# A CIN kernel on eight cores: zero matmuls in the ramp, later gathers, a later weight piece

## The chip, the cores and the metric

One Trainium2 chip, eight cores. Each core takes 128 of the 1024 examples and runs the same program; nothing is exchanged between them. The metric is device time in microseconds (us) of the slowest core. Engines: TensorE (PE), VectorE (DVE), ScalarE (ACT), GpSimd (POOL), and SyncE (SP), which here issues transfers.

## The reference, cut to what matters

Each example has 39 fields, each looked up in its table as a row of 16 numbers. Three layers of a compressed interaction network follow, each with 128 maps, then a small network on top.

```python
# x0 = xk: (examples, 39, 16); w[l] as (39, fields of xk, 128)
for l in range(3):
    out = einsum('bid,bjd,ijs->bsd', x0, xk, w[l]) + bias[l][None, :, None]
    outs.append(out); xk = out
res = sum(concatenate(outs[1:], axis=1), axis=-1)   # maps of layers 1 and 2, summed over 16
# top: (dense 16 + 256) -> 512 -> 256 -> 1, with relu between
```

## The kernel before

**Tiles and groups.** A core's 128 examples x 16 numbers are 16 tiles of 8 examples, so a tile is 128 columns. Tiles come in seven groups of 1, 2, 1, 3, 3, 3 and 3 tiles (group 0 is tile 0, group 1 tiles 1 and 2, and so on). GpSimd fetches the table rows with 44 indirect DMAs, `gather(q)` (L364, issue at L367), 117 rows of 16 numbers each: 0 to 2 belong to group 0, 3 to 8 to group 1, 9 to 11 to group 2. Each adds to its group's semaphore `s_emb[g]`.

**Layer 0** of a group uses the symmetry of the pair products: VectorE multiplies rows by shifted rows (`pair_product`, L771, operation L786), TensorE contracts them with folded weights (`layer0`, L599, L607, into x_ps). Groups 0 and 1 get their shifted rows by matmuls with a selection matrix (`move`, L653, L666), from blocks of the gathered rows that VectorE (`blocks_out`, L768) and ScalarE (`block_out`, L447) write as emb_first. Later groups go through DRAM: SP's `store` (L317) and `load` (L327, L331). When a group's layer 0 is done, ScalarE writes x_hi (`x1_high`, L483) and VectorE x_lo (`x1_low`, L792), the two parts of a split in two fp32r terms.

**Layer 1** is the bulk. A tile has 10 chunks of 4 fields (the last of 3), and a chunk is three matmuls of 512 columns (`chunk`, L575; L595 w_hi by x_hi, L596 w_lo by x_hi, L597 w_hi by x_lo) into one of five banks of t_ps. ScalarE scales even chunks (L494), VectorE accumulates odd ones (L836), and GpSimd adds up the parts (`sum_parts`, L370). Layer 1's weights w1 come in five pieces of 8 fields (`load_w1` on SP, L292, L294, into p_sb), 512 KB each, the last 448. For each chunk ScalarE writes w_hi (`w1_high`, L439) and VectorE w_lo (`w1_low`, L799). Piece 2 feeds chunks 4 and 5. In tile 0, chunk c waits until w_lo of chunk c is there (`s_wlo`). For each tile `products` (L632) follows, and at the end layer 2 and the top network.

**What sets the order.** Each engine has its program written out. The class `Slots` (L104) places layer 0 of group g among the chunks of the group before it: FIRST_LAYER_SLOTS[g] is (start, step, to_mm); a pair product stands behind chunk start + step * q, its matmuls to_mm chunks behind it; x_hi follows one chunk after the last of them and x_lo two, but no later than the last chunk ahead of the group. Before tile 0 TensorE runs `move(0)`, `layer0(0)` in four steps, `turn_x0(0)` (L621); behind chunk 2 stands the first half of `move(1)`. `keep_warm` (L670, L673) multiplies a constant tile, `warm`, and nobody reads the result; `WARM` is 0 before, and one such matmul stands near the end (WARM_END).

On SP, piece 0 of w1 waits for layer 0's weights, pieces 1 and 2 for group 0's gathers, 3 and 4 for group 1's; the stores and loads of the later groups stand behind them.

Of the kernel before, what the change touches and what calls it, by code (L numbers as in the profile page):

```python
# [47 lines left out]
LAST = TILES - 1  # L48


WARM, WARM_PAIRS, WARM_END = 0, (0, 0, 0, 0), (1, 1)
LAST_SUMS = 6


# [24 lines left out]

FIRST_LAYER_SLOTS = (None, None, (0, 2, 3), (-8, 2, 4), (5, 3, 4), (0, 3, 6), (0, 3, 6))


def width(c):
# [47 lines left out]
def cin_kernel(nc, ids_f, table, select, dense_t, mask, fields, w0ab, b0, w1, b1, w2, b2,  # L133
# [5 lines left out]
    with ctx:  # L139
# [152 lines left out]
        def load_w1(engine, c):  # L292
            a, e = w1_piece(c)
            engine.dma_start(w1_raw[:, a * MAPS:e * MAPS].rearrange("p (i s) -> p i s", s=MAPS),  # L294
                             w1[:, a * MAPS:e * MAPS].rearrange("p (i s) -> p i s", s=MAPS)).then_inc(s_w1[c], 16)
# [5 lines left out]
        def _(sp):  # L301
# [32 lines left out]
            sp.wait_ge(s_w0, 16)  # L334
            load_w1(sp, 0)
            sp.wait_ge(s_emb[0], 16 * GATHER_C[0])
            for c in range(1, 3):
                load_w1(sp, c)
            sp.wait_ge(s_emb[1], 16 * GATHER_C[1])
            for c in range(3, CHUNKS // 2):  # L340
                load_w1(sp, c)
            for g in range(MOVED, 5):
                store(g)
# [19 lines left out]
        def _(pool):  # L363
# [38 lines left out]
                pool.tensor_tensor(x2_t[:, tile % 4, :], u[:, 0, :], u[:, 1, :], ALU.add).then_inc(s_x2, 1)  # L402

            pool.wait_ge(s_idx, 1)
            for q in range(GATHER_0[2]):
                gather(q)
            pool.wait_ge(s_mm0, STEP_0[1])
            gather(9)
            pool.wait_ge(s_t, 1)
            gather(10)  # L410
            pool.wait_ge(s_t, 2)
# [24 lines left out]
        def _(act):  # L436
# [94 lines left out]
            x0t_out(0)  # L531
            w1_high(2)
            w1_high(3)
            w1_high(4)
            w1_high(5)
            act.activation(b2_16[:, :], b2_col[:, :], ACT.Copy, scale=float(DIM)).then_inc(s_b2, 1)
            for tile in range(TILES):
                g = GROUP_OF[tile]
                for c in range(CHUNKS):
                    at, sg = CHUNKS * tile + c, (tile - FIRST[g]) * CHUNKS + c  # L540
                    for h, slots in SLOTS:
                        if at == slots.x1_high:
                            x1_high(h)
                    if at == 1:
                        block_out(1)
                    if at == 2:
                        rep_out(1)
                    if c in ACT_CHUNKS:
                        scale_chunk(tile, c)
                    if at in (2, 4):  # L550
                        w1_high(4 + at)
                        w1_high(5 + at)
                    for h, slots in SLOTS:
                        if at == slots.turned:
                            x0t_out(h)
                    if GROUP_TILES[g] == 1:
                        if sg < BATCH_T:
                            diagonal(g, sg)
                    elif sg % 2 == 1 and sg // 2 < BATCH_T:
                        diagonal(g, sg // 2)  # L560
                    if c == 4 and tile >= LAG:
                        p_out(tile - LAG)
# [11 lines left out]
        def _(pe):  # L574
# [143 lines left out]
                layer0(0, q)  # L718
            pe.wait_ge(s_const, 16 * 5)
            turn_x0(0)  # L720
            for tile in range(TILES):
                for c in range(CHUNKS):
                    at = CHUNKS * tile + c
                    chunk(tile, c)
                    if at == 2:
                        move(1, (None, 0, 1))
                    if at == 4:
                        move(1, (2, 3))
# [32 lines left out]
        def _(dve):  # L761
# [89 lines left out]
                dve.tensor_tensor(act_part[:, tile % 2, 0, :], dve_part[:, tile % 2, 0, :],  # L851
                                  dve_part[:, tile % 2, 1, :], ALU.add).then_inc(s_join, 1)

            dve.memset(warm[:, :], 1.0).then_inc(s_warm, 1)
            dve.wait_ge(s_ids, 16)
            dve.tensor_tensor(idx[:, :], ids_sb[:, 0, :], ids_sb[:, 1, :], ALU.add).then_inc(s_idx, 1)
            dve.memset(x0_t[:, :, :, FIELDS:COLS], 1.0).then_inc(s_set, 1)
# [8 lines left out]
            x1_low(0)  # L866
            w1_low(2)
            w1_low(3)
            w1_low(4)
            w1_low(5)  # L870
            blocks_out(1)
            for tile in range(TILES):
                for c in range(CHUNKS):
# [16 lines left out]
                    for h, slots in SLOTS:  # L890
                        for q in range(len(STEPS[h])):
                            if at == slots.pair[q]:
                                pair_product(h, q)
                    if 2 <= at <= 5:
                        w1_low(4 + at)
            dve.wait_ge(s_late, 16 * 8)
            for m in (1, 3, 5):
                top_out(m)
# [87 lines left out]
```

## Time and profile before

| | us |
| --- | --- |
| median of three runs | 191.87 (191.44 to 192.48) |
| the profiled execution | 192.64 |
| its span (slowest core, 3) | 190.4 |
| spans of the eight cores | 186.7 to 190.4 |
| TensorE busy | 172.7 (91% of the span) |
| VectorE, GpSimd, ScalarE busy | 142.6, 127.9, 126.4 |

Times in rows are from the start of the core's span. In a timeline a row is a run of like instructions: start, time covered, engine, line, operation, out<-in, shape and count; in brackets, how long the engine had been idle before the row and what released it. Matmuls overlap, so the distance from one start to the next is a matmul's price, not its duration. Busy shares are averages over the whole program; the first 25 us are the ramp, in which TensorE starts at about 10 us and then stops several times, and from there on it is nearly without gaps.

### The profile page before, as it was taken

To read this page: it belongs to the slowest core of one execution; us is meant where nothing else is said; L and a number is where in the kernel's file an instruction comes from. 1 tells how busy PE (TensorE), PEld (TensorE's weight loads), DVE (VectorE), ACT (ScalarE), POOL (GpSimd) and SP (SyncE) were. 2 spreads that over 40 slices of the span, in tenths; PEclk is the share of its full clock that TensorE was granted. 3 is DMA by queue.
4 is the path that set the end of the run, shared out by engine and by line. 5 is a ranking of instruction groups with operands and counts; after the bars stand their busy time and mean duration, and the time that the engine had idled before them with its cause. 6 is when DMAs were issued, how large, how long until landed. Compare 5 with 4: busy or idle time off the path is not lost.

```text
span 190.4 us, 2931 instructions; the slowest of 8 cores (186.7 to 190.4 us)
## 1 busy us (share of the span) xinstructions
PE 172.7 (91%) x808; PEld 138.6 (73%) x808; DVE 142.6 (75%) x410; ACT 126.4 (66%) x428; POOL 127.9 (67%) x135
## 2 busy tenths in 40 slices
PE   0075999999999799999979999999999999989995
PEld 0075788887777587777757777887777887868994
DVE  1225797987999788998769986999986987894001
ACT  0133776889677599756868776979767999872012
POOL 1784664788889898868784889999585919680000
PEclk9999699999999999999999999999999999999999
DMA  5581614137101499821550001700000000000000
GB/s 95 152 289 42 207 19 116 26 53 225 40 7 28 105 256 341 295 91 28 103 203 5 2 3 29 279 24 0 0 0 0 5 0 0 2 0 3 0 0 0
DMA packets 7419, 14.63 MB, mean 77 GB/s; under 512 B 2722, under 2 KB 5194, under 8 KB 7276
## 3 DMA queue, kind: packets, MB, share of 16 engines
q1 hardware_dynamic: 5866, 13.98, 24.6%
q0 software_dynamic: 1408, 0.34, 1.9%
q10 hardware_dynamic: 130, 0.14, 0.3%
q8 instruction: 6, 0.10, 0.2%
q14 instruction: 9, 0.07, 0.1%
HBM read 13.93 MB, written 0.52 MB: 76 GB/s over the span
## 4 chain that ended last, share of the span: by engine, by line
PE 55%; POOL 23%; DMA 11%; issue 6%; DVE 3%; SPq 1%; POOLq 0%; ACT 0%; DVEq 0%; ACTq 0%
POOL act_part L377 13%; PE t_ps L595 11%; PE t_ps L596 10%; PE t_ps L597 10%; POOL emb L367 8%; PE x_ps L607 8%; PE sh_ps L680 5%; DMA x_shift<-x_dram 4%; DMA w_raw<-w0ab 4%; PE p_ps L632 2%; PE t_ps L666 2%; DMA x_dram<-emb 2%; DVE dve_part L836 2%; DMA emb<-table,idx 1%; POOL x_t L402 1%
## 5 line engine op out<-in xcount | busy, mean ns | idle before, releaser
L494 ACT ACTIVATE act_part<-t_ps,x_t 128x128 f32<-128x128 f32 x320 | 91.9, 377 | 30.6 <-PE t_ps L597 26.3
L836 DVE SCALAR_TENSOR_TENSOR dve_part<-t_ps,x_t,dve_part 128x128 f32<-128x128 f32 x272 | 76.6, 342 | 10.2 <-PE t_ps L597 9.6
L595 PE MATMUL t_ps<-w_hi,x_hi 128*128 128x512 f32 (+1 forms) x160 | 75.5, 472 | 4.4 <-DVE x_lo L792 3.2
L377 POOL TENSOR_TENSOR act_part<-act_part 128x256 f32<-128x256 f32 (+1 forms) x67 | 65.7, 980 | 18.7 <-DVE act_part L847 5.8
L596 PE MATMUL t_ps<-w_lo,x_hi 128*128 128x512 f32 (+1 forms) x160 | 63.0, 394 | 0.0
L597 PE MATMUL t_ps<-w_hi,x_lo 128*128 128x512 f32 (+1 forms) x160 | 62.9, 393 | 0.0
L367 POOL DMA_INDIRECT emb<-table,idx x44 | 47.9, 1089 | 20.6 <-issue 10.3
L595 PEld LDWEIGHTS t_ps<-w_hi,x_hi 128*128 128x128 f32 x160 | 30.4, 190 | 14.7 <-DVE x_lo L792 2.1
L596 PEld LDWEIGHTS t_ps<-w_lo,x_hi 128*128 128x128 f32 x160 | 30.6, 191 | 9.0
L597 PEld LDWEIGHTS t_ps<-w_hi,x_lo 128*128 128x128 f32 x160 | 30.5, 191 | 6.6
L607 PE MATMUL x_ps<-pair,w_sum 117*128 117x384 f32 (+2 forms) x98 | 30.9, 420 | 0.0
L786 DVE TENSOR_TENSOR pair<-x_rep,x_shift 117x384 f32<-117x384 f32 (+1 forms) x31 | 25.1, 810 | 4.0 <-DMA x_shift<-x_dram 3.9
L475 ACT ACTIVATE x_diag<-x_t,mask_sb 128x120 f32<-128x120 f32 (+2 forms) x56 | 27.3, 503 | 0.9 <-issue 0.9
L607 PEld LDWEIGHTS x_ps<-pair,w_sum 117*128 117x128 f32 x98 | 17.3, 199 | 3.2 <-DVE pair L786 0.5
L666 PE MATMUL t_ps<-emb_first,sel 117*117 117x128 f32 (+1 forms) x18 | 4.3, 423 | 10.5 <-DVE emb_first L768 10.5
L666 PEld LDWEIGHTS t_ps<-emb_first,sel 117*117 117x117 f32 x18 | 3.9, 303 | 10.7 <-issue 10.5
L632 PE MATMUL p_ps<-x_diag,x_t 128*128 128x320 f32 x30 | 10.6, 436 | 0.7 <-POOL x_t L402 0.7
L815 DVE TENSOR_SCALAR hid<-x_ps,bt_col 128x128 f32<-128x128 f32 x1 | 0.4, 351 | 11.8 <-PE x_ps L691 11.8
L680 PEld LDWEIGHTS sh_ps<-p_sb,w_sb 128*128 128x128 f32 x78 | 8.9, 192 | 0.0
L680 PE MATMUL sh_ps<-p_sb,w_sb 128*128 128x128 f32 x78 | 8.9, 275 | 0.0
L402 POOL TENSOR_TENSOR x_t<-act_part 128x128 f32<-128x128 f32 x15 | 7.7, 511 | 1.2
L382 POOL TENSOR_TENSOR act_part<-act_part 128x512 f32<-128x512 f32 x5 | 6.5, 1292 | 2.4 <-ACT act_part L494 2.4
(68 smaller groups left out, 114.2 us busy)
## 6 DMA issues: line engine op xcount, KB each, us to landing
x_shift<-x_dram SPq DMA_DIRECT2D x4, 877.5 KB
w_sb<-L_rec_w SPq DMA_DIRECT2D x1, 2496.0 KB
p_sb<-L_rec_w SPq DMA_DIRECT2D x4, 512.0 KB
x_shift<-x_dram SPq DMA_DIRECT2D x4, 351.0 KB
wt_sb<-W_top SPq DMA_DIRECT2D x2, 512.0 KB
w_raw<-w0ab SPq DMA_DIRECT2D x1, 819.0 KB
emb<-table,idx POOLq DMA_INDIRECT x44
x_rep<-x_dram SPq DMA_DIRECT2D x4, 175.5 KB
```

The source lines that it names most:

```text
L367: pool.indirect_dma_start(emb[0:rows, q * DIM:(q + 1) * DIM], None, table, bass.IndirectOffsetOnAxis(ap=idx[0:rows, q:q + 1], axis=0)).the ...
L377: pool.tensor_tensor(u[:, to:to + count, :], u[:, to:to + count, :], u[:, of:of + count, :], ALU.add).then_inc(s_sum, 1)
L475: act.activation(x0_diag[:, g % 2, 0:t, :, batch], x0_t[:, g % 2, 0:t, :], ACT.Copy, scale=mask_sb[:, batch:batch + 1]).then_inc(s_diag, 1)
L494: ins = act.activation(act_part[:, tile % 2, PER * ACT_CHUNKS.index(c) + w, :], t_ps[:, (CHUNKS * tile + c) % BANKS, w * MAPS:(w + 1) * MAPS],
L595: pe.matmul(dst, hi, w1_hi[:, cols], start=True, stop=False)
L596: pe.matmul(dst, hi, w1_lo[:, cols], start=False, stop=False)
L597: pe.matmul(dst, lo, w1_hi[:, cols], start=False, stop=True).then_inc(s_t, 1)
L607: ins = pe.matmul(dst, w0_sum[:, k * MAPS:(k + 1) * MAPS], pair_part(pair, g, q)[:, (k - a) * n:(k - a + 1) * n], start=(k == 0), stop=(k ...
L632: pe.matmul(p_ps[:, 0:COLS * BATCH_T], x2_t[:, tile % 4, :], x0_diag[:, g % 2, t, :, :].rearrange("p i b -> p (i b)"), start=True, stop=Tr ...
L680: ins = pe.matmul(sh_ps[:, 0:BATCH_C], w2_sb[:, i, :], p_sb[:, i, :], start=(i == 0), stop=(i == FIELDS - 1))
L786: dve.tensor_tensor(pair_part(pair, g, q).rearrange("p (k n) -> p k n", n=n), first, second, ALU.mult).then_inc(s_pair, 1)
L836: dve.scalar_tensor_tensor(out=acc, in0=src, scalar=x0, in1=other, op0=ALU.mult, op1=ALU.add).then_inc(s_acc, 1)
```

## The change

- WARM becomes 18: 18 matmuls of `warm`, bf16 with 512 columns, into p_ps ahead of `move(0)`. WARM_X1 = 4 stand behind `turn_x0(0)`, ahead of chunk 0; WARM_MOVE = 6 behind chunk 2, ahead of `move(1)`. `warm` now holds zeros.
- GpSimd issues gathers 6, 7 and 8, the last three of group 1, behind its wait for the first tile's layer 0 (`s_mm0`), where gather 9 stood alone.
- SP issues w1's piece 2 behind the wait for group 1's gathers, ahead of pieces 3 and 4.
- ScalarE and VectorE split the chunks of w1 accordingly later: 4 and 5 inside tile 0 behind chunks 2 and 3, the rest behind chunks 4 to 6.
- FIRST_LAYER_SLOTS[3] changes from (-8, 2, 4) to (-8, 2, 3): group 3's pair products stay, its matmuls come one chunk earlier, and x_hi and x_lo with them.

```diff
-WARM, WARM_PAIRS, WARM_END = 0, (0, 0, 0, 0), (1, 1)
+WARM_X1, WARM_MOVE = 4, 6
+WARM, WARM_PAIRS, WARM_END = 18, (0, 0, 0, 0), (1, 1)
-FIRST_LAYER_SLOTS = (None, None, (0, 2, 3), (-8, 2, 4), (5, 3, 4), (0, 3, 6), (0, 3, 6))
+FIRST_LAYER_SLOTS = (None, None, (0, 2, 3), (-8, 2, 3), (5, 3, 4), (0, 3, 6), (0, 3, 6))
             sp.wait_ge(s_emb[0], 16 * GATHER_C[0])
-            for c in range(1, 3):
-                load_w1(sp, c)
+            load_w1(sp, 1)
             sp.wait_ge(s_emb[1], 16 * GATHER_C[1])
-            for c in range(3, CHUNKS // 2):
+            for c in range(2, CHUNKS // 2):
                 load_w1(sp, c)
...
             pool.wait_ge(s_idx, 1)
-            for q in range(GATHER_0[2]):
+            for q in range(GATHER_0[1] + 3):
                 gather(q)
             pool.wait_ge(s_mm0, STEP_0[1])
-            gather(9)
+            for q in range(GATHER_0[1] + 3, GATHER_0[2] + 1):
+                gather(q)
...
             w1_high(3)
-            w1_high(4)
-            w1_high(5)
...
-                    if at in (2, 4):
-                        w1_high(4 + at)
-                        w1_high(5 + at)
+                    if at in (2, 4, 5):
+                        w1_high({2: 4, 4: 6, 5: 8}[at])
+                        w1_high({2: 5, 4: 7, 5: 9}[at])
...
             turn_x0(0)
+            keep_warm(WARM_X1, p_ps[:, :])
...
                     if at == 2:
+                        keep_warm(WARM_MOVE, p_ps[:, :])
                         move(1, (None, 0, 1))
...
-            dve.memset(warm[:, :], 1.0).then_inc(s_warm, 1)
+            dve.memset(warm[:, :], 0.0).then_inc(s_warm, 1)
...
             w1_low(3)
-            w1_low(4)
-            w1_low(5)
             blocks_out(1)
...
-                    if 2 <= at <= 5:
-                        w1_low(4 + at)
+                    for r in {2: (4,), 3: (5,), 4: (6, 7), 5: (8,), 6: (9,)}.get(at, ()):
+                        w1_low(r)
```

GpSimd from its first gather on, before (the semaphores in brackets are waited for: s_idx for the indices, s_mm0 for layer 0, s_t for chunks, s_moved for the second group's moves):

```order
6 L367 DMA emb<-table,idx 117x16 [waits s_idx]
7 L367 DMA emb<-table,idx 117x16 x8
8 L367 DMA emb<-table,idx 117x16 [waits s_mm0]
9 L367 DMA emb<-table,idx 117x16 [waits s_t] x3
10 L367 DMA emb<-table,idx 117x16 [waits s_moved]
```

The same place after:

```order
6 L367 DMA emb<-table,idx 117x16 [waits s_idx]
7 L367 DMA emb<-table,idx 117x16 x5
8 L367 DMA emb<-table,idx 117x16 [waits s_mm0]
9 L367 DMA emb<-table,idx 117x16 x3
10 L367 DMA emb<-table,idx 117x16 [waits s_t] x3
```

Three gathers have moved from ahead of the wait for layer 0 to behind it, and gather 9 follows them.

SP's pieces of w1, before (b_row is a constant; s_emb0 and s_emb1 are the gathers of groups 0 and 1):

```order
6 L309 DMA b_row<-L_rec_b 128x128
7 L294 DMA p_sb<-L_rec_w 128x1024 [waits s_w0]
8 L294 DMA p_sb<-L_rec_w 128x1024 [waits s_emb0]
9 L294 DMA p_sb<-L_rec_w 128x1024
10 L294 DMA p_sb<-L_rec_w 128x1024 [waits s_emb1]
11 L294 DMA p_sb<-L_rec_w 128x896
```

And after:

```order
6 L310 DMA b_row<-L_rec_b 128x128
7 L295 DMA p_sb<-L_rec_w 128x1024 [waits s_w0]
8 L295 DMA p_sb<-L_rec_w 128x1024 [waits s_emb0]
9 L295 DMA p_sb<-L_rec_w 128x1024 [waits s_emb1]
10 L295 DMA p_sb<-L_rec_w 128x1024
11 L295 DMA p_sb<-L_rec_w 128x896
```

The third piece has moved behind the wait for s_emb1.

TensorE around the first step of group 3's layer 0 (L607, tile 2), before:

```order
109 L595 MATMUL t_ps<-w_hi,x_hi 128x512 [waits s_act]
110 L596 MATMUL t_ps<-w_lo,x_hi 128x512
111 L597 MATMUL t_ps<-w_hi,x_lo 128x512
112 L595 MATMUL t_ps<-w_hi,x_hi 128x512 [waits s_acc]
113 L596 MATMUL t_ps<-w_lo,x_hi 128x512
114 L597 MATMUL t_ps<-w_hi,x_lo 128x512
115 L607 MATMUL x_ps<-pair,w_sum 128x384 [waits s_xlo,s_pair]
```

And after, where the step is L606:

```order
113 L594 MATMUL t_ps<-w_hi,x_hi 128x512 [waits s_act]
114 L595 MATMUL t_ps<-w_lo,x_hi 128x512
115 L596 MATMUL t_ps<-w_hi,x_lo 128x512
116 L606 MATMUL x_ps<-pair,w_sum 128x384 [waits s_xlo,s_pair]
117 L594 MATMUL t_ps<-w_hi,x_hi 128x512 [waits s_acc]
118 L595 MATMUL t_ps<-w_lo,x_hi 128x512
119 L596 MATMUL t_ps<-w_hi,x_lo 128x512
```

The step stands behind the chunk that waits for s_act instead of behind the next one.

## Rows read from the trace of the kernel before

**Rows 1.** Timeline of core 5, TensorE, the ramp

```profile
10.95 3.73 PE L666 MATMUL t_ps<-emb_first,sel 117*117 117x128 f32 x16 [10.95 <-DVE emb_first L768]
...
17.83 0.47 PE L595 MATMUL t_ps<-w_hi,x_hi 128*128 128x512 f32 x1 [0.93 <-DVE x_lo L792]
...
21.03 0.69 PE L666 MATMUL t_ps<-emb_first,sel 117*117 117x256 f32 x2 [0.86 <-ACT emb_first L447]
...
24.66 0.58 PE L595 MATMUL t_ps<-w_hi,x_hi 128*128 128x512 f32 x1
```

**Rows 2.** Timeline of core 3, TensorE, chunk 0

```profile
18.49 0.65 PE L595 MATMUL t_ps<-w_hi,x_hi 128*128 128x512 f32 x1 [2.00 <-DVE x_lo L792]
18.93 0.63 PE L596 MATMUL t_ps<-w_lo,x_hi 128*128 128x512 f32 x1
```

**Rows 3.** Windows, core 3: length; PE, PEld, DVE, ACT, POOL busy; PEclk, DMA, GB/s

```profile
18.00:22.00 4.00, 3.51 (x9) 2.77 (x10) 3.83 (x10) 3.88 (x12) 2.13 (x3) 0.58 0.33 99
22.00:35.00 13.00, 13.00 (x62) 10.88 (x61) 9.70 (x27) 8.89 (x30) 8.21 (x9) 1.00 0.35 97
```

**Rows 4.** Timeline of core 5, GpSimd: gathers 6, 8, 9 and 11

```profile
12.35 1.00 POOL L367 DMA_INDIRECT emb<-table,idx  x1 [0.27 <-issue]
...
14.88 1.00 POOL L367 DMA_INDIRECT emb<-table,idx  x1 [0.27 <-issue]
17.05 1.00 POOL L367 DMA_INDIRECT emb<-table,idx  x1 [1.17 <-PE x_ps L607]
...
20.33 1.00 POOL L367 DMA_INDIRECT emb<-table,idx  x1 [0.27 <-PE t_ps L597]
```

**Rows 5.** Timeline of core 5, ScalarE: x_hi

```profile
16.85 0.37 ACT L483 ACTIVATE x_hi<-x_ps,b_col 128x128 fp32r<-128x128 f32 x1 [3.22 <-PE x_ps L607]
```

**Rows 6.** Timeline of core 5, VectorE: memset, emb_first, one w_lo

```profile
0.92 0.48 DVE L854 MEMSET warm<- 128x512 bf16 x1 [0.92 <-PEq L906]
...
20.31 0.43 DVE L768 TENSOR_SCALAR emb_first<-emb,sel 117x96 f32<-117x96 f32 x2
...
24.16 0.69 DVE L799 TENSOR_TENSOR w_lo<-p_sb,w_hi 128x512 fp32r<-128x512 f32 x1
```

**Rows 7.** Tile p_sb, core 5, from 18.3 us: w1's last two pieces

```profile
L294 SPq DMA_DIRECT2D p_sb<-L_rec_w x2: 328/380/431, 18.3 to 18.7; - x2
...
DMA to landing us min/median/max: 4.0/4.4/4.8
```

**Rows 8.** Tile emb, core 5, 13 to 16 us: gathers 6 to 8

```profile
DMA to landing us min/median/max: 3.4/3.7/4.5
```

**Rows 9.** Tile emb, core 7, 32 to 35 us: two later gathers

```profile
DMA to landing us min/median/max: 2.2/2.3/2.3
```

**Rows 10.** Timeline of core 3, TensorE: the constant's matmul near the end

```profile
172.54 0.39 PE L673 MATMUL t_ps<-warm 128*128 128x512 bf16 x1
172.77 0.71 PE L646 MATMUL p_ps<-x_diag,dve_part 128*128 128x160 f32 x4
```

**Rows 11.** Timeline of core 5, TensorE: group 3's first step, then chunk 40

```profile
46.98 0.91 PE L607 MATMUL x_ps<-pair,w_sum 117*128 117x384 f32 x2
...
62.92 0.50 PE L595 MATMUL t_ps<-w_hi,x_hi 128*128 128x512 f32 x1 [1.19 <-DVE x_lo L792]
```

**Rows 12.** Timeline of core 5, VectorE: group 3's first pair product

```profile
44.91 2.02 DVE L786 TENSOR_TENSOR pair<-x_rep,x_shift 117x384 f32<-117x384 f32 x1
```

**Rows 13.** Timeline of core 3, TensorE, tile 7

```profile
98.59 0.50 PE L595 MATMUL t_ps<-w_hi,x_hi 128*128 128x512 f32 x1 [1.12 <-DVE dve_part L836]
```

**Rows 14.** Timeline of core 3, ScalarE: x_hi

```profile
17.50 0.37 ACT L483 ACTIVATE x_hi<-x_ps,b_col 128x128 fp32r<-128x128 f32 x1 [4.31 <-PE x_ps L607]
```

**Rows 15.** Timeline of core 0, TensorE: chunk 0

```profile
17.71 0.47 PE L595 MATMUL t_ps<-w_hi,x_hi 128*128 128x512 f32 x1 [2.31 <-DVE x_lo L792]
```

**Rows 16.** Timeline of core 7, TensorE: the first moves

```profile
9.58 3.73 PE L666 MATMUL t_ps<-emb_first,sel 117*117 117x128 f32 x16 [9.58 <-DVE emb_first L768]
```

**Rows 17.** Tile x_shift, core 5, from 20 us: products

```profile
L786 DVE TENSOR_TENSOR pair<-x_rep,x_shift x10: 418/568/2022, 35.1 to 56.9; 117x384 f32<-117x384 f32 x8, 117x256 f32<-117x256 f32 x2
```

## The prediction

> **What bounds the kernel now.** I read the cores first: core 3 ends last, at 190.4 us. The profiled execution took 192.64 us, 2.24 outside its span and 0.77 above the median of 191.87; I make the sum against 192.64 and take the 0.77 off at the end. Then the stretches: from 22 us on TensorE is busy without a gap to 35 us [rows 3], and the rows of all eight cores run from tile 1's first chunk to the end with the same distances, apart from late transfers on single cores. So whatever tile 0 gains or loses arrives at the end one to one, and the question is when chunk 4 of tile 0 starts: 24.66 on core 5, which stands here for the five cores that look alike [rows 1].
>
> The ramp on core 5 reads: the first moves start at 10.95 and take 3.73 us for 16 matmuls [rows 1]; ScalarE's x_hi, the first reader of layer 0, starts at 16.85 [rows 5]; chunk 0 at 17.83 after 0.93 us idle; the second group's moves at 21.03 after 0.86 idle, released by emb_first, which VectorE and ScalarE make from 20.31 on [rows 6], behind their w_lo and w_hi pieces, though SP passed the same group's wait at 18.3 [rows 7]. The gathers are issued 1.27 us apart, the last of the second group at 14.88, 2.2 us before the signal on which gather 9 waits (17.05) [rows 4].
>
> Core 3 differs in its signal: chunk 0 waits 2.00 us and then runs at 0.44 us a matmul, while the granted clock is 0.58 in that stretch, the level of 1.2 GHz [rows 2, 3]; core 0 shows a gap of 2.31 without a fall [rows 15].
>
> **The change, part by part.**
>
> *Gathers 6 to 8 and w1's third piece.* This is a new chain with three waits in a row. Before, SP issued piece 2 directly behind piece 1, and it was on the chip long before chunk 4. Now SP waits for the second group's last gather, and that gather waits for layer 0. On core 5, with layer 0 where it is now: gathers at 17.05, 18.32, 19.59 (pitch of [rows 4]); the last lands 2.3 us after its issue, the value of a quiet queue [rows 9], because the first pieces of w1 are in by then; the busy value is 3.7 [rows 8]. So 21.9. SP issues piece 2 there, and a piece issued behind this same wait took 4.0 to 4.8 us [rows 7]: 25.9. Then one w_hi and one w_lo, both priced as a w_lo (0.69 [rows 6]): chunk 4 at 27.3 where it was 24.66, **+2.65**. Bounds: a piece that lands in 3.4 us as the quick gathers did, 2.05; gathers at 3.7 and a piece at 4.8, 4.85. Behind it in ScalarE's order stand only tile 0's own chunks, and pieces 3 and 4 are issued 0.4 us apart [rows 7], so chunks 5 to 9 wait no more. Gathers 9 to 11, the third group's, come later too, the last at 23.4 in place of 20.33 [rows 4]; that group's first product runs at 35.1, some 14.8 us behind that issue [rows 17], and tile 1 is itself 2.65 later, so 14.3 remain for store and load. I cost that at nothing; should the cover be gone, it is those missing 0.5 us.
>
> A page's rule speaks for less: the Trainium skill, "DMA: Bandwidth & Descriptors", "Anatomy of one DMA — SWDGE (gpsimd) path", fits a transfer as 2.0 us plus its bytes at 436 GB/s. For a piece of 512 KB that would be an estimate of 3.2 us, and the sum would be 0.8 lower; the row of this very transfer says 4.0 at least, and the row decides.
>
> *The same chain without piece 2.* TensorE's own way to chunk 4 gets later too: emb_first at 21.9 in place of 20.31 moves the second group's moves from 21.03 to 22.6, and chunk 4, which starts 3.63 behind them [rows 1], to 26.3: +1.6. That is hidden behind the 27.3, but it is the floor if the piece comes early.
>
> *w_lo and w_hi later.* VectorE and ScalarE lose two pieces each ahead of the second group's blocks; they run instead behind chunk 2 (as the chain above has them). Nothing is added.
>
> *Zeros.* 18 matmuls from 1.4 us, the end of the memset [rows 6]. One of 512 columns takes 0.23 at full clock, from one record's start to the next [rows 10], and 0.44 at half, as core 3's chunks show [rows 2]: 18 x 0.44 = 7.9, so they end at 9.3 at the latest, ahead of the earliest core's first move at 9.58 [rows 16]. No direct cost. The four behind turn_x0 take 0.9 (at half 1.8) in a gap of 0.93; the six behind chunk 2 take 1.4 in a wait that grew by 1.6. Both hidden; without that cover 0.9 and 1.4.
>
> What they buy is a clock at 2.4 GHz during the first moves. The 16 moves took 3.73, 0.23 each at 128 columns; at twice the clock they would take half, and with the first steps of layer 0 behind them the signal comes at most 2.3 earlier. But between the zeros' end (5.5 if all run at full clock, 9.3 at half) and 10.95 TensorE idles for 1.6 to 5.4 us. On core 3 an idle stretch of 2.00 was followed by matmuls at half clock, on core 0 one of 2.31 was not [rows 2, 15]. The value for the slowest of eight cores is nearer to the row with the fall: I take 0, with 2.3 as the other end.
>
> *Group 3's layer 0 one chunk earlier.* Chunk 40 waits 1.19 us for x_lo [rows 11], 1.17 to 1.19 on all cores. One chunk of lead (0.7 us a chunk) closes most of it. But the first step now meets its pair product: that product starts at 44.91 and takes 2.02 [rows 12], the step ran at 46.98 [rows 11], and one chunk earlier it would wait about 0.7 to 0.9 for it. Net **-0.4** (0 to -1.2). On a core whose later shifted rows come late, as on core 3 with its 1.12 at 98.59 [rows 13], this gain is swallowed by that wait.
>
> *Sum.* A typical core: +2.65 - 0.4 = +2.25. For core 3: its signal was 0.65 later than core 5's (17.50 [rows 14] against 16.85), and it had the 1.12 of [rows 13]; neither is in the code, and I count on half of the 1.77 to come again on the slowest core, so 0.9 off. 192.64 + 2.25 - 0.9 - 0.77 = **193.2 us**.
>
> **The rivals.**
>
> *The clock holds until the first rows, and it gets faster.* The whole ramp is then 2.3 us earlier: signal at 14.5, gathers at 14.75, 16.0, 17.3, landing at 19.6, piece 2 at 23.6, chunk 4 at 25.0 in place of 24.66: +0.3; with the slot -0.1; 192.64 - 0.1 - 0.9 - 0.77 = **190.9**, and down to 190.3 if the full 1.2 of the slot comes. It decides from about 1.5 us of full clock in the moves, on every core. For it: core 0's 2.31 without a fall. Against it: with half of the zeros at either clock they end at 7.4, and 3.5 us of idle time is longer than core 3's 2.00.
>
> A rule of the Trainium skill speaks for this rival: "TensorE: Matmul & The Clock Gate", Part 1, says that the throttled state is the default and that a busy array releases it, which zeros would do as well as data; it also has idle stretches between bursts bring the half clock back, so it leaves open which comes first here.
>
> *The third piece is not last.* If the piece lands within 3.0 us, TensorE's own way decides: +1.6 - 0.4 = +1.2, and 192.64 + 1.2 - 0.9 - 0.77 = **192.2**. For it: the queue is empty when it is issued. Against it: 4.0 for the same transfer behind the same signal [rows 7].
>
> *The zeros do nothing and the chain costs its upper bound*: +4.85 - 0 on a core with a late signal gives 195 and more; it is the tail of the forecast, not a case of its own.
>
> **How the numbers follow.** Forecast 193.2, chance 0.50, own range 192.4 to 194.9; first rival (190.9) 0.30; second (192.2) 0.20. The bounds of 0.5% (what a measurement of this kernel can tell from no change) are 190.9 and 192.8. Slower: 0.40 of the first case and 0.04 of the third. Faster: half of the first rival, 0.15, and 0.02. Same: the rest, 0.39. The range leaves out some of either end: 190.5 to 194.7.
>
> **What would show it.** In the changed profile: the second group's last gather at about 19.6 and landing near 22; piece 2 issued then, and chunk 4 on most cores held by w_lo, near 27; the first moves still 3.7 long. If they take 1.9, the rival holds; if chunk 4 follows its neighbours without idle time, the second. Chunk 40 without its gap, and a wait of 0.7 to 0.9 for the pair product near 47 (plus the shift), would show the slot's two sides. Wrong altogether I would be if the gathers, freed from their queue, let the first group's rows land earlier, or if the zeros end after the first rows are there.

## The result, and the profile after

The changed kernel took 1.0182 times the time of the kernel before [1.0141, 1.0223]: 194.2 to 196.3 us, mean 195.1, against a median of 191.66. (Two of its six executions, in which a whole die ran at a lower clock, are left out of this and of all that follows.) The forecast was 193.2 with a range up to 194.7: the sign was right, the size 1.9 us short.

The profiled execution took 194.44 us. Its cores:

```profile
core 0: 189.3 us, clock 0.991
core 1: 190.9 us, clock 0.991
core 2: 187.5 us, clock 1.000
core 3: 191.4 us, clock 0.982
core 4: 189.9 us, clock 1.000
core 5: 192.2 us, clock 0.991
core 6: 189.2 us, clock 1.000
core 7: 191.9 us, clock 0.982
```

Before, two cores of eight were below 1.000; now five are, and the slowest three are all among them. The mean over the eight spans is 190.3, 2.1 above the 188.2 of the profile before. Over the four executions the mean core is at 190.35 and the slowest at 192.6, on average; the kernel before had 187.9 to 188.1 and 189.2 to 189.7 in the runs beside the experiments. So the **mean core lost 2.3 us and the slowest core 3.2**. These two numbers will be needed for every run below.

The ramp of core 5, TensorE, answers to [rows 1]:

```profile
1.20 6.04 PE L672 MATMUL p_ps<-warm 128*128 128x512 bf16 x18 [1.20 <-DVE warm L855]
10.62 2.37 PE L665 MATMUL t_ps<-emb_first,sel 117*117 117x128 f32 x16 [3.39 <-DVE emb_first L769]
...
22.93 0.69 PE L665 MATMUL t_ps<-emb_first,sel 117*117 117x256 f32 x2 [2.40 <-DVE emb_first L769]
...
27.76 0.50 PE L594 MATMUL t_ps<-w_hi,x_hi 128*128 128x512 f32 x1 [0.85 <-issue]
...
30.53 0.58 PE L594 MATMUL t_ps<-w_hi,x_hi 128*128 128x512 f32 x1
```

The zeros end at 7.24. The first moves take 2.37 where they took 3.73. Then TensorE waits 2.40 for the second group's rows, and chunk 4 starts at 27.76 where it was 24.66. The links of that chain, on GpSimd, ScalarE and VectorE of core 5 (to [rows 4 to 6]):

```profile
16.10 0.99 POOL L367 DMA_INDIRECT emb<-table,idx  x1 [4.34 <-PE x_ps L606]
...
18.74 1.00 POOL L367 DMA_INDIRECT emb<-table,idx  x1 [0.27 <-issue]
```

```profile
15.90 0.37 ACT L484 ACTIVATE x_hi<-x_ps,b_col 128x128 fp32r<-128x128 f32 x1 [2.59 <-PE x_ps L606]
...
26.35 1.15 ACT L440 ACTIVATE w_hi<-p_sb 128x512 fp32r<-128x512 f32 x2 [1.27 <-DMA p_sb<-L_rec_w]
```

```profile
22.43 0.45 DVE L769 TENSOR_SCALAR emb_first<-emb,sel 117x96 f32<-117x96 f32 x2 [4.22 <-DMA emb<-table,idx]
...
27.01 0.69 DVE L800 TENSOR_TENSOR w_lo<-p_sb,w_hi 128x512 fp32r<-128x512 f32 x1 [0.87 <-issue]
```

On core 2 the clock stayed at 2.4 GHz from the end of the zeros on (granted 1.000):

```profile
9.99 1.98 PE L665 MATMUL t_ps<-emb_first,sel 117*117 117x128 f32 x16 [2.76 <-DVE emb_first L769]
...
19.70 0.69 PE L665 MATMUL t_ps<-emb_first,sel 117*117 117x256 f32 x2 [1.45 <-DVE emb_first L769]
...
24.58 0.51 PE L594 MATMUL t_ps<-w_hi,x_hi 128*128 128x512 f32 x1 [0.90 <-DVE w_lo L800]
```

The first moves take 1.98, yet chunk 4 is where it was before (24.66). The length of the idle stretch does not sort the cores: on core 2 it was 2.76 and the clock held; on core 3 it was shorter, and the clock fell all the same:

```profile
9.84 3.52 PE L665 MATMUL t_ps<-emb_first,sel 117*117 117x128 f32 x16 [1.91 <-DVE emb_first L769]
```

On core 3 the clock fell a second time, in the wait ahead of chunk 4. TensorE there, and the windows around it (columns as in [rows 3]):

```profile
26.89 0.60 PE L594 MATMUL t_ps<-w_hi,x_hi 128*128 128x512 f32 x1 [2.04 <-DVE w_lo L800]
...
28.13 1.91 PE L665 MATMUL p_ps<-emb_first,sel 117*117 117x256 f32 x4
...
31.30 0.59 PE L594 MATMUL t_ps<-w_hi,x_hi 128*128 128x512 f32 x1
```

```profile
27.00:30.50 3.50, 3.50 (x9) 2.64 (x10) 1.82 (x6) 2.24 (x8) 0.84 (x1) 0.52 0.21 45
30.50:36.00 5.50, 5.50 (x28) 4.67 (x27) 5.41 (x15) 3.77 (x13) 2.14 (x3) 0.99 0.38 102
```

TensorE is busy all through 27.0 to 30.5, at a granted clock of 0.52, the level of 1.2 GHz. From chunk 4 to chunk 5 core 3 needs 4.41 us, core 5 at full clock 2.77: **one fall here costs 1.6 us**. Core 7 has the same. Core 4 loses its time elsewhere, behind chunk 4; TensorE, ScalarE, VectorE and GpSimd:

```profile
30.59 0.50 PE L594 MATMUL t_ps<-w_hi,x_hi 128*128 128x512 f32 x1 [2.51 <-DVE w_lo L800]
```

```profile
28.15 1.14 ACT L495 ACTIVATE act_part<-t_ps,x_t 128x128 f32<-128x128 f32 x4 [3.68 <-PE t_ps L596]
```

```profile
28.28 0.69 DVE L787 TENSOR_TENSOR pair<-x_rep,p_ps 117x512 f32<-117x512 f32 x1 [2.46 <-PE x_ps L606]
```

```profile
25.54 1.15 POOL L367 DMA_INDIRECT emb<-table,idx  x1 [0.30 <-issue]
28.51 1.00 POOL L367 DMA_INDIRECT emb<-table,idx  x1 [1.83 <-remote]
```

Chunk 4 (24.24 on this core) had ended at 25.2, and the next moves were done by 26.5. Three engines that wait for TensorE start within 0.4 us of each other, at 28.15 to 28.51; I call that a **late signal**. Core 6 has one too, of 1.4 us.

The chunk 4 starts of the eight cores moved by +1.36 us on average (26.39, 26.13, 24.58, 26.89, 24.24, 27.76, 24.61, 27.02). Behind chunk 4, the falls on cores 3 and 7 (1.6 each) and the late signals on core 4 (2.5) and core 6 (1.4) add 7.1 us over eight cores, 0.9. Group 3's step gives 0.27 back; core 5, TensorE, to [rows 11]:

```profile
50.17 0.91 PE L606 MATMUL x_ps<-pair,w_sum 117*128 117x384 f32 x2 [0.70 <-DVE pair L787]
...
65.84 0.50 PE L594 MATMUL t_ps<-w_hi,x_hi 128*128 128x512 f32 x1 [0.23 <-DVE x_lo L793]
```

1.36 + 0.9 - 0.27 = 2.0, against 2.1 measured for the mean core.

The slowest core, 5, has neither a second fall nor a late signal behind chunk 4. Two other things make it last: chunk 4 starts latest there (27.76), and in tile 10 it stops for VectorE, which had waited 2.2 us for shifted rows, as core 3 did in tile 7 before [rows 13]:

```profile
127.73 0.50 PE L594 MATMUL t_ps<-w_hi,x_hi 128*128 128x512 f32 x1 [0.88 <-DVE dve_part L837]
```

From chunk 40 to chunk 150 core 5 needs 98.65 us, where six of the others need 97.2.

### The profile page after: what moved, and what is told of

Read it like the earlier page. It is cut to its first block, busy times and chain, and to the rows that moved or that the text cites. A ratio compares the mean times of both kernels' runs of the same rounds, so it can differ in the third digit from the quotient of the medians.

```text
span 192.2 us, 2987 instructions; the slowest of 8 cores (187.5 to 192.2 us)
## 1 busy us (share of the span) xinstructions
PE 179.6 (93%) x836; PEld 139.4 (73%) x836; DVE 142.2 (74%) x410; ACT 127.0 (66%) x428; POOL 127.7 (66%) x135
## 4 chain that ended last, share of the span: by engine, by line
PE 36%; POOL 26%; DMA 18%; issue 10%; DVE 7%; SPq 1%; POOLq 0%; ACT 0%; DVEq 0%
POOL act_part L377 15%; POOL emb L367 9%; DMA x_shift<-x_dram 8%; PE t_ps L594 6%; PE t_ps L596 6%; PE t_ps L595 6%; PE x_ps L606 5%; DMA emb<-table,idx 5%; PE sh_ps L679 5%; DVE dve_part L837 4%; DMA w_raw<-w0ab 4%; DMA x_dram<-emb 2%; POOL x_t L402 2%; PE t_ps L665 2%; PE p_ps L631 2%
## 5 line engine op out<-in xcount | busy, mean ns | idle before, releaser
L367 POOL DMA_INDIRECT emb<-table,idx x44 | 48.6, 1104 | 22.0 <-issue 9.8
L595 PE MATMUL t_ps<-w_lo,x_hi 128*128 128x512 f32 (+1 forms) x160 | 62.3, 390 | 0.0
L606 PE MATMUL x_ps<-pair,w_sum 117*128 117x384 f32 (+2 forms) x98 | 31.6, 430 | 0.7 <-DVE pair L787 0.7
L606 PEld LDWEIGHTS x_ps<-pair,w_sum 117*128 117x128 f32 x98 | 18.1, 209 | 3.9 <-DVE pair L787 1.1
L672 PE MATMUL p_ps<-warm 128*128 128x512 bf16 x28 | 8.5, 465 | 1.2 <-DVE warm L855 1.2
L665 PE MATMUL t_ps<-emb_first,sel 117*117 117x128 f32 (+1 forms) x18 | 3.1, 322 | 5.8 <-DVE emb_first L769 5.8
```

The lines of the kernel that those rows point to most:

```text
L367: pool.indirect_dma_start(emb[0:rows, q * DIM:(q + 1) * DIM], None, table, bass.IndirectOffsetOnAxis(ap=idx[0:rows, q:q + 1], axis=0)).the ...
L595: pe.matmul(dst, hi, w1_lo[:, cols], start=False, stop=False)
L606: ins = pe.matmul(dst, w0_sum[:, k * MAPS:(k + 1) * MAPS], pair_part(pair, g, q)[:, (k - a) * n:(k - a + 1) * n], start=(k == 0), stop=(k ...
```

## The experiments

In the table, "mean" and "slowest" are the changes of the mean and of the slowest core's span, in us, averaged over the executions, against the kernel before on the same chip; "falls" is the number of cores per execution with a mean granted clock under 0.997 (the kernel before has 0.6 to 0.8); "late" is the number of cores, in the profile, on which ScalarE starts x_hi more than 0.8 us behind the start of layer 0's last matmul, where 0.37 is usual by the trace (the expectations below say 0.31).

| run | ratio [95%] | mean | slowest | falls | late |
|---|---|---|---|---|---|
| the changed kernel | 1.0182 [1.0141, 1.0223] | +2.3 | +3.2 | 5.0 | 0 |
| e1 zeros alone | 1.0098 [1.0069, 1.0128] | +0.02 | +1.31 | 5.3 | 3 |
| e2 gathers and piece | 1.0291 [1.0270, 1.0313] | +3.92 | +4.94 | 6.0 | 0 |
| e3 slot alone | 1.0004 [0.9981, 1.0027] | -0.15 | +0.09 | 0.9 | 2 |
| e4 zeros and slot | 1.0118 [1.0076, 1.0159] | +0.03 | +1.66 | 5.8 | 4 |
| e5 gathers alone | 1.0212 [1.0185, 1.0240] | +3.54 | +4.14 | 5.5 | 0 |
| e6 piece alone | 1.0056 [1.0020, 1.0092] | +0.16 | +1.01 | 1.5 | 1 |
| e8 30 zeros | 1.0070 [1.0042, 1.0099] | -0.13 | +1.31 | 1.3 | 4 |
| e10 zeros in the gaps alone | 0.9991 [0.9965, 1.0017] | -0.02 | -0.23 | 0.0 | 2 |
| f10 changed, 32 zeros | 1.0165 [1.0106, 1.0223] | +2.46 | +3.45 | 3.0 | 0 |
| f11 changed, gathers back | 1.0038 [1.0010, 1.0065] | +0.20 | +0.69 | 5.8 | 1 |
| f12 changed, piece back | 1.0118 [1.0069, 1.0166] | +1.13 | +2.43 | 5.0 | 0 |
| n1 f12 with 32 and 10 zeros | 1.0029 [1.0003, 1.0054] | +0.39 | +0.77 | 0.2 | 0 |
| g13 changed, 32 zeros, waits filled | 1.0072 [1.0027, 1.0117] | +1.59 | +1.76 | 0.3 | 0 |
| p1 f10 with gathers back | 1.0047 [1.0006, 1.0088] | -0.31 | +0.94 | 1.8 | 4 |
| p2 p1, piece behind layer 0 | 1.0070 [1.0031, 1.0109] | -0.34 | +1.21 | 2.0 | 3 |

### One part alone

**e1, the zeros**, into the kernel before:

```
+WARM_X1, WARM_MOVE = 4, 6
-WARM, ... = 0, ...
+WARM, ... = 18, ...
+            keep_warm(WARM_X1, p_ps[:, :])        # behind turn_x0(0)
+                        keep_warm(WARM_MOVE, p_ps[:, :])   # behind chunk 2
```

> The zeros alone (18, 4 and 6, of zeros), everything else as before. Chain theory (the loss comes from the gathers that wait for layer 0 and the third w1 piece that waits for them): nothing is lost here; where the clock holds into the first moves (all 16 in 2.0 us in place of 3.73, as core 2 of the changed kernel shows) layer 0's signal comes about 1 to 2 us earlier, and chunk 4 with it as far as the second group's rows allow; ratio to before 0.992 to 1.000. Zeros theory (the clock that falls in the middle of the first moves, and zeros that stand in front of real work, are what costs): at least half of the changed kernel's loss is here, ratio 1.008 or more.

1.0098: the number of the theory that the zeros cost. But they cost the mean core nothing (+0.02); they drive the cores apart. TensorE of core 7, where the clock held, and of core 1, where it fell within the moves:

```profile
10.38 1.98 PE L667 MATMUL t_ps<-emb_first,sel 117*117 117x128 f32 x16 [3.19 <-DVE emb_first L771]
...
22.14 0.58 PE L596 MATMUL t_ps<-w_hi,x_hi 128*128 128x512 f32 x1
```

```profile
10.55 2.29 PE L667 MATMUL t_ps<-emb_first,sel 117*117 117x128 f32 x16 [3.31 <-DVE emb_first L771]
...
18.31 0.47 PE L596 MATMUL t_ps<-w_hi,x_hi 128*128 128x512 f32 x1 [1.57 <-DVE x_lo L795]
...
25.33 0.58 PE L596 MATMUL t_ps<-w_hi,x_hi 128*128 128x512 f32 x1
```

After almost the same idle time (3.19 and 3.31) the one core has chunk 4 at 22.14, the other at 25.33: the fall, and a late x_hi besides. The time of the kernel is the slowest core's. In this profile that is core 3 (190.5), whose clock held in the moves (1.98 again) and whose x_hi is 2.5 behind the last matmul; so the falls alone are not shown to be what e1 pays for.

**e2, the gathers, the third piece and the splits** (these as in the change's own diff), without zeros and slot:

```
-            for c in range(1, 3):
-                load_w1(sp, c)
+            load_w1(sp, 1)
             sp.wait_ge(s_emb[1], 16 * GATHER_C[1])
-            for c in range(3, CHUNKS // 2):
+            for c in range(2, CHUNKS // 2):
...
-            for q in range(GATHER_0[2]):
+            for q in range(GATHER_0[1] + 3):
                 gather(q)
             pool.wait_ge(s_mm0, STEP_0[1])
-            gather(9)
+            for q in range(GATHER_0[1] + 3, GATHER_0[2] + 1):
+                gather(q)
```

> The later gathers and the later third piece with its later splits, no zeros and the old slots. Chain theory: the whole loss and more, since no earlier signal softens it: chunk 4 of tile 0 at about 27 to 28 on a typical core (24.7 before), 2 us of idle time ahead of it, half clock behind that wait on some cores; ratio 1.016 to 1.030. Zeros theory: at most 1.008.

1.0291, worse than the whole change. Chunk 4 starts 2.95 us later on the mean of the cores (forecast +2.65), and half clock follows the new wait, ahead of chunk 4, on cores 0, 1, 3 and 6. In this profile the mean core ends 3.1 later than in the profile before, so nearly all of its loss is in by chunk 4; it is the fastest of the six executions, and over all six the mean core loses 3.92.

**e3, the slot; e4, zeros and slot**: this line alone, and with e1's diff.

```
-FIRST_LAYER_SLOTS = (None, None, (0, 2, 3), (-8, 2, 4), ...
+FIRST_LAYER_SLOTS = (None, None, (0, 2, 3), (-8, 2, 3), ...
```

> Group 3's layer 0 one chunk earlier, alone. Both theories: the gap of 1.19 us ahead of chunk 40 goes, a wait of 0.7 us for the pair product comes at group 3's first step, net 0.3 us from chunk 25 to chunk 40 as in the changed kernel; ratio 0.996 to 1.000. If the wait grows to 1.7 us, as on one core of the changed kernel, it is 1.000 to 1.004.

> The changed kernel with gathers, third piece and splits put back to where they were before: zeros and slot only. Chain theory: the loss is gone and both small gains remain, ratio 0.988 to 0.999. Zeros theory: the loss stays, 1.008 or more.

The slot is worth 0.15 to the mean core and nothing that can be measured to the kernel (1.0004); e4 is e1 again.

**e5, the gathers alone**: the last five changed lines of e2's diff. **e6, the third piece and its splits alone**: the rest of it.

> Only gathers 6 to 8 behind layer 0; third piece and splits as before, no zeros, old slots. The chain theory in my prediction's form (w1's third piece is the last link): TensorE's own way decides, the second group's moves at 22.4 to 22.8 as in the run with both parts (21.0 before), chunk 4 at about 26.1 (24.7 before), ratio 1.008 to 1.014, half or less of the loss of both parts. Rival (the late rows alone do it, the piece is hidden behind them): ratio 1.022 or more.

> Only the third piece behind the second group's gathers, with the later splits; gathers as before, no zeros, old slots. SP passes that wait at about 17 to 18.3 as before, the piece lands 3.5 to 4.9 later at 22 to 23, chunk 4's split is done by about 23.5 to 24: hidden behind TensorE's own way, which even starts earlier, since emb_first no longer stands behind four splits. Chain theory (the piece costs only on top of late gathers): ratio 0.992 to 1.002. Rival (the piece's place costs by itself): 1.008 or more.

The gathers alone cost 1.0212, just under the rival's 1.022; the piece 1.0056, between its two forecasts. The third piece is thus not what decides in e2: late rows alone do nearly all of it. The windows of core 0 in e5 show how:

```profile
20.00:23.20 3.20, 0.70 (x3) 0.21 (x2) 0.89 (x2) 1.30 (x6) 2.50 (x2) 0.99 0.07 5
23.20:30.00 6.80, 6.24 (x15) 4.81 (x16) 3.68 (x11) 3.65 (x11) 4.04 (x5) 0.50 0.56 149
30.00:36.00 6.00, 6.00 (x29) 5.07 (x28) 4.63 (x13) 3.53 (x12) 3.99 (x4) 1.00 0.37 59
```

TensorE idles (busy 0.70 of 3.20 us), and then works 6.8 us at 0.50. Of it 6.24 is work, which at full clock takes about half, 3.1: the wait is paid a second time.

**e8 and e10, other numbers of zeros** in e1: 30 ahead of the first rows in place of 18, and none there, with the two gaps filled as in e1.

```
-WARM, ... = 18, ...
+WARM, ... = 30, ...        # e8; e10: 0
```

> The zeros alone again, with 30 in place of 18 ahead of the first moves, so that they end near 10 and the first moves follow with less than 2 us of idle time. Theory that the 18 cost by the clock that falls between or inside the first rows on some cores, and so by the spread over the cores (with 18 the mean of the cores was as before and the slowest 1.5 us later): no core's clock falls, the first moves take 2.0 on all, the mean of the cores' spans drops by 1 us, ratio 0.990 to 0.998. Rival (zeros cost by standing in front of rows or by what TensorE does at full clock next to the other engines): ratio stays at 1.007 or more.

> Only the zeros in the two gaps (4 and 6), none ahead of the first moves. Theory that the 18 are at fault: the first moves take 3.73 as before, the clock does not fall ahead of chunk 0 on any core, ratio 0.996 to 1.001. Rival (the zeros in the gaps stand in front of real work): chunk 0 or the second group's moves start later than before by 0.5 us or more, ratio 1.005 or more.

e10 takes the falls away altogether (0.0 per execution) and gains nothing: 0.9991. So those of the kernel before cost it nothing that can be measured, unless the ten zeros cost as much. With 30 zeros falls are rarer too (1.3 against 5.3), and yet 1.0070, with the same 1.31 on the slowest core as e1. Here the late signals, which the kernel before has too (1.4 to 1.8 us), reach 2.7 and 4.0 us on two cores. ScalarE of core 3:

```profile
18.24 0.37 ACT L484 ACTIVATE x_hi<-x_ps,b_col 128x128 fp32r<-128x128 f32 x1 [6.03 <-remote]
```

That is 2.7 us behind the start of layer 0's last matmul (15.56); the four late cores are all on one die, and the other die's cores end early, at 185.9 to 187.6.

### One part undone

**f10**, the changed kernel with `WARM = 32` in place of 18; **f11**, with the gathers back where they were; **f12**, with the third piece and the splits back; **n1**, f12 with 32 zeros ahead and 10 behind chunk 2. The diffs of f11 and f12 (its splits as they were before the change), against the changed kernel:

```
-            for q in range(GATHER_0[1] + 3):
+            for q in range(GATHER_0[2]):
...
-            for q in range(GATHER_0[1] + 3, GATHER_0[2] + 1):
-                gather(q)
+            gather(9)
```

```
-            load_w1(sp, 1)
+            for c in range(1, 3):
+                load_w1(sp, c)
             sp.wait_ge(s_emb[1], 16 * GATHER_C[1])
-            for c in range(2, CHUNKS // 2):
+            for c in range(3, CHUNKS // 2):
```

> The changed kernel with 32 in place of 18 zeros ahead of the first moves, so that they end near 10. Clock theory (of the changed kernel's loss a good part is the clock that falls between the 18 zeros and the end of layer 0 on five of eight cores): x_hi 3.6 us after the first move on all cores, chunk 4 at 24 to 25 on all, ratio 1.004 to 1.010 in place of 1.018. Rival (the order of gathers and third piece sets the end, whatever the clock): 1.014 or more.

> The changed kernel with gathers 6 to 8 put back ahead of layer 0. In all runs so far with the gathers there, x_hi came 0.9 to 3.9 us after layer 0's last matmul on some of cores 0 to 3, and 0.31 on every core where they stand behind layer 0. Theory that those gathers delay the signal: the delay is back on cores 0 to 3 and absent on 4 to 7; the rows of the second group are in by 17 to 18.3; ratio 1.006 to 1.014. Rival (the delay has to do with w1's traffic, and the third piece is away): no delay, ratio 0.995 to 1.003.

> The changed kernel with the third piece of w1 and the splits put back to their old places. My prediction's step, that the third piece is the last link at chunk 4 and costs 1 us on top of the late rows: ratio 1.008 to 1.014 in place of 1.018, no wait ahead of chunk 4. Rival (the rows alone set it): 1.016 or more. By the signal-delay theory x_hi comes 0.31 after layer 0's last matmul on all cores although w1's traffic is back in that stretch.

> A version put together from the parts that did what they should: gathers 6 to 8 behind layer 0 (no late signal), 32 zeros that reach the first moves, 4 ahead of chunk 0 and 10 in the wait for the second group's rows, third piece and splits in their old places, the new slot. If the clock stays full on all cores: x_hi at first move + 3.6 (13.2 to 15), the second group's rows in at 18.5 to 19.5, moves at 19 to 20, chunk 4 at 22.7 to 23.7 (24.6 before); ratio 0.988 to 0.998. If the clock falls somewhere on one of eight cores in most runs: 1.000 to 1.010.

f10: with 32 zeros x_hi comes 3.6 us after the first moves' start on seven of eight cores and 4.4 on the other (5.3 in the changed kernel, where the clock falls within them), and it is worth nothing to the kernel: 1.0165, with waits of 0.8 to 2.2 us for the third piece and falls behind them. The order behind layer 0 sets the time, not the clock ahead of it. f11: the gathers carry most of the loss, 1.0182 to 1.0038; the delay that was expected on cores 0 to 3 came on core 7 alone, so neither forecast held. f12: the piece carries about 0.6%, as its forecast from the prediction's step had it; the intervals overlap. n1 has next to no falls and no late piece, and a loss of 0.3% is left; in its profile signals come late at a later place on cores 4, 5 and 7.

### The falls, and the late signals

Still open was what filling the waits gives (**g13**: f10 with 14 zeros in place of 6, and 8 more ahead of chunk 4), and whether gathers that stay early bring the late signals back at full clock (**p1**: f10 with the gathers back; **p2**: p1 with the third piece issued behind layer 0's signal).

```
-WARM_X1, WARM_MOVE = 4, 6
+WARM_X1, WARM_MOVE, WARM_W1 = 4, 14, 8
+                    if at == 3:
+                        pe.wait_ge(s_rep, MOVED)
+                        keep_warm(WARM_W1, t_ps[:, 4, :])
```

```
             load_w1(sp, 1)
+            sp.wait_ge(s_mm0, STEP_0[1])
+            load_w1(sp, 2)
             sp.wait_ge(s_emb[1], 16 * GATHER_C[1])
-            for c in range(2, CHUNKS // 2):
+            for c in range(3, CHUNKS // 2):
```

> The changed kernel with zeros over every wait of the ramp: 32 ahead of the first moves, 14 (6) in the wait for the second group's rows, and 8 new ones ahead of chunk 4, in the wait for w1's third piece. Clock theory (a second fall, in the wait ahead of chunk 4, which ran chunks 4 to 5 at 4.4 us in place of 2.8 on two cores of the changed kernel and on three of eight with 32 zeros, is a good part of the loss, since the slowest core counts): granted clock 1.00 from the first moves to 40 us on all cores, ratio 1.008 to 1.013. Rival (the waits and the late signals are the loss, the clock is not): ratio 1.015 or more.

> Gathers early as before, third piece and splits late as in the change, the new slot, 32 zeros. If the late signal needs the gathers and w1's traffic together (it came on 2 to 4 of 8 cores with both in layer 0, on 1 of 8 with the third piece away, on none with the gathers away): x_hi 3.6 us after the first move on at least six cores, chunk 4 at 22 to 24, held by the third piece on some; ratio 0.988 to 0.998. If the gathers alone delay it at full clock, as with 30 zeros and the piece early (3.9 us on one core): 1.002 to 1.010.

> As the run before it, with the third piece issued when layer 0's signal comes (about 14.5) in place of waiting for the second group's gathers (17 to 18.3). The piece lands about 3 us earlier, so no core waits for it ahead of chunk 4; if that wait was what is left, ratio 0.985 to 0.996 and better than the run before it by 0.2 to 0.4%; if the piece's traffic then meets the gathers and the chunks' signals come late instead, the same or worse than it.

g13: with the waits filled the falls go from 3.0 to 0.3 per execution, the mean core's loss from 2.46 to 1.59, the slowest's from 3.45 to 1.76, and the ratio from 1.0165 to 1.0072 (on two chips and with intervals that meet, so the size is rough). Where a late signal comes all the same, TensorE still stands; core 1:

```profile
25.85 2.08 PE L606 MATMUL x_ps<-pair,w_sum 117*128 117x256 f32 x4 [2.12 <-issue]
```

Those four matmuls take 2.08 where core 5 of the changed kernel takes 1.03 for four of this shape: the clock has fallen, in this profile on cores 1 and 3 alone. The eight zeros then stand in front of chunk 4 and take 2.57 there.

p1 has the fastest mean core but one, 0.31 under the kernel before, and is still slower by 0.47%: four cores have a late x_hi, by 1 to 2 us, and the slowest core loses 0.94. p2 does not mend that. No version beat the kernel before by more than the noise.

## Why the prediction was right in sign and wrong in size

**Typical core, +2.25: measured +2.3, by errors that cancel.** The chain itself was mis-sized: over e2's executions it costs 3.92 where the prediction had +2.65. In e2's profile chunk 4 is 2.95 later and the end 3.1, with half clock on four cores that the prediction does not price; where the slower executions lose the rest no trace shows. Against it stands what the zeros buy: the changed kernel's mean core is 190.35, e2's 191.86, so zeros and slot give back 1.5 (on different chips), where the prediction had 0.4.

**Link by link on core 5**: the gathers start at 16.10 in place of the expected 17.05, because the first moves are shorter. The last gather, issued at 18.74, is in at 22.43, when VectorE starts on it: 3.7 us, the busy value of [rows 8]. The prediction took the quiet 2.3 "because the first pieces of w1 are in by then", and that was right on the seven other cores, where SP passes the same wait 2.2 to 2.5 us behind the issue. The tile emb of core 0, gathers 6 to 8:

```profile
L367 POOL DMA_INDIRECT emb<-table,idx x3: 992/997/1073, 15.3 to 18.0; - x3
DMA to landing us min/median/max: 2.4/2.4/2.4
```

So core 5 lost 1.3 us by one slow landing, whose cause is open. Piece 2 was priced at 4.0, from the two pieces behind it [rows 7], which the prediction calls the same transfer; on cores 2, 1, 0 and 3 it took 4.0, 4.2, 4.6 and 5.1. The tile's answer for core 2:

```profile
L295 SPq DMA_DIRECT2D p_sb<-L_rec_w x1: 327/327/327, 19.2 to 19.2; - x1
DMA to landing us min/median/max: 4.0/4.0/4.0
```

The rows decided rightly against the estimate of 3.2 from the fit of the Trainium skill ("DMA: Bandwidth & Descriptors", "Anatomy of one DMA — SWDGE (gpsimd) path"), which lies below all four. The page gives that fit for DMAs issued from GpSimd, and SP issues the pieces, so the page itself is not tested here. The two splits took 1.41 (26.35 to 27.76) against 1.4.

**Zeros: "No direct cost", and for what they buy "I take 0".** Right for the mean core when they stand alone (+0.02), wrong for the kernel (+1.0%, e1). The forecast saw that one core might keep its clock and another not, and took the value of the core with the fall. It did not see that on the cores that gain nothing there is also something to lose: e1's cores 1 to 3 have an x_hi 1.7 to 2.5 us behind the last matmul, and its slowest core loses 1.31, for a reason that stays open. The comparison of idle times, on which the prediction weighed this rival, does not decide: 2.76 held, 1.91 fell. The rival "the clock holds" failed on the cores (three of eight held in the profile), and f10, where it held on nearly all, shows that it would not have given 190.9 either: there chunk 4 starts at 25.85 on the mean core, where the rival had 25.0, and falls and late signals follow. (By the rival's own terms its lower end is 190.1, not 190.3.) What the Trainium skill says of the throttled default, of the busy array that releases it and of idle stretches that bring it back ("TensorE: Matmul & The Clock Gate", Part 1) agrees with both sides of this trace: behind the zeros core 2 makes the moves in 1.98 in place of 3.73, and behind an idle stretch of 2.04 core 3 works at a granted 0.52.

**The failed step: from the typical core to the slowest.** The prediction says: "neither is in the code, and I count on half of the 1.77 to come again on the slowest core, so 0.9 off". So the slowest core was to lose 0.9 less than the typical one; it lost 0.9 more than the mean (3.2 against 2.3). That is 1.8 of the missing 1.9 us. Core 3's late signal and late transfer were taken for chance events, half of which would come again. The late signal ahead of chunk 0 is in fact gone from all eight cores, but the change adds other events of that size on single cores:

- *Chunk 4 itself spreads.* Before, the eight cores start it within 23.5 to 25.7. After, cores 2, 4 and 6, where the clock held in the first moves, start it at 24.2 to 24.6, 0.1 later than before on average, and the five others at 26.1 to 27.8, 2.1 later. The gain that makes the mean come out is on cores that do not count.
- *The waits that it makes can be paid twice.* "the six behind chunk 2 take 1.4 in a wait that grew by 1.6. Both hidden" prices the zeros, not the clock behind what is left of a wait. Core 5's 2.40 was followed by no fall, but 2.04 and 2.12 ahead of chunk 4 on cores 3 and 7, where no zeros stand, were, and a fall costs 1.6 there. g13 fills the waits: the slowest core's loss halves, and what it loses beyond the mean core goes from 1.0 in f10 to 0.2.
- *Late transfers on the slowest core of the profile*, 5: 1.3 by one gather, and the stop in tile 10, which came again whole and not by half.
- *Late signals behind chunk 4*, 2.5 and 1.4, on cores 4 and 6. Both cores are early, and they end at 189.9 and 189.2: here these signals raise the mean and not the slowest.

That these events cost something is shown; how the 0.9 divides between them is open, since one execution was profiled and the fallen cores change from one to the next.

**The third piece as the last link.** It is that in the profile (w_lo releases chunk 4 on cores 2 and 3), but it makes the smaller part of the time: without the late piece (f12) the ratio is still 1.0118, without the late gathers (f11) 1.0038. The mean core of f12 loses 1.13 in place of 2.3, so the piece costs about 1.2 on top of the late rows, where the prediction had 1.0 (27.3 against 26.3); without zeros it is only 0.4 (e5 against e2, on different chips). The condition of the rival "the third piece is not last", a landing within 3.0 us, did not come (4.0 to 5.1).

**The slot: -0.4, measured -0.27** in the trace (chunk 25 to chunk 40 takes 17.23 where it took 17.50), with the wait of 0.70 for the pair product that was expected (0.7 to 0.9). On core 1 that wait was 1.75, and the stretch took 18.26 where it took 17.51.

## What to carry to other kernels

A wait that a change puts in front of TensorE is to be priced with the clock that it may leave behind: here some waits of 2 to 3 us were followed by 1.6 to 3 us of loss at 1.2 GHz, and others (2.40 on core 5, 2.51 on core 4) were not. When the time is the slowest of eight cores, compute the mean core and the slowest apart; an edit can leave the mean alone and still cost 1 us on the slowest core (e1: +0.02 and +1.31; e6: +0.16 and +1.01). Zeros that reach up to the next work hold the clock (first moves of 1.9 to 2.0 us on all cores of f10), which did not help the kernel by itself; zeros that end earlier (1.9 to 3.4 us in the changed kernel) bring a gain on some cores only, and the slowest core has none of it.

## What was not expected of the hardware

**Signals from TensorE come late while gathers are being issued.** In the kernels whose gathers 6 to 8 stand ahead of layer 0, x_hi is late on some cores in every profile: the kernel before 3 of 8, then 3, 2, 4, 1, 4, 2, 1, 4 and 3 for e1, e3, e4, e6, e8, e10, f11, p1 and p2, with 0.9 to 4.0 us between the last matmul's start and x_hi. In the seven kernels where they stand behind it (the changed one, e2, e5, f10, f12, n1, g13), 0 of 56 cores. Moving the gathers therefore has a benefit, and its price is larger: p1 and g13, on the same chip, differ by the place of the gathers and the zeros in the waits; g13's mean core is 1.9 us slower, its slowest only 0.8. Of the 27 late cores 26 are among cores 0 to 3, one die; the other is core 7 in f11. How the gathers hold the signal up is not shown: the trace names only a "remote" releaser. In n1 and the changed kernel late signals come again further back, while gathers run. But there gathers alone do not explain them: core 4 of the kernel before issues gathers at 24.07, 25.36 and 26.66 in the same stretch, and none of its cores stops ahead of chunk 6.

**Falls of the clock in the kernel before cost nothing that can be measured.** e10 removes every one of them in twelve executions and changes nothing (0.9991), unless its ten zeros cost as much as they give. The second group's moves start at 19.6 to 22.3 in its profile, where they started at 19.9 to 22.2.
